# Four graph layers on a 4096x4096 adjacency: alternating sweeps in 512x512 tiles, and (A h) W in three layers

### What is the reference?

```python
h = jnp.maximum(_layernorm(x, axis=-1), 0.0);  x = x + _L0_gnn_ref(h, adj, W0, b0)   # relu(An @ (h @ W0) + b0)
h = jnp.maximum(_layernorm(x, axis=-1), 0.0);  x = x + _L1_gnn_ref(h, adj, W1, b1)   # hyperbolic
h = jnp.maximum(_layernorm(x, axis=-1), 0.0);  x = x + _L2_gnn_ref(h, adj, W2, b2)   # (An @ h) @ W2.T + b2
h = jnp.maximum(_layernorm(x, axis=-1), 0.0);  x = x + _L3_gnn_ref(h, adj, W3)       # relu(adj @ (h @ W3))

# layers 0 and 2:  A = adj + I;  D = 1/sqrt(sum(A, axis=1));  An = A * D[:, None] * D[None, :]
# layer 1:  t = logmap0(proj(mobius_add(proj(mobius_matvec(W1, h)), bias)));  s = adj @ t
#           xt = relu(logmap0(proj(expmap0(s))));  out = proj(expmap0(xt))
```

### What was edited?

The sweeps are planned as one list of 256 tiles, in an order that alternates. The last tiles of one layer and the first of the next are interleaved: where chunks of the new layer's s are known, the sums of a slab begin as a `part`, are copied to `part`, and join the slab's `end` sum later. Every tile is loaded whole (128x2048) into one of seven slots for each layer that uses it, and split anew; `res` and `diag` go, and upper row blocks for the row sums come as 28 pieces of the same size. In layers 0, 2 and 3 the contraction takes h itself, and W replaces the identity where the sum is turned back. The identity of A + I is added to diagonal tiles by GpSimd. There are four accumulators instead of two, two copies of `s_hi` and `s_lo`, and VectorE instead of ScalarE takes the finished sum from the accumulator. The order of each engine's steps is laid down in `PLAN`.

```diff
-RING = 7
+SLOTS = 7
+BANKS = 4
+def tile_order():
...
+    for i, c in [(5, 6), (4, 5), (4, 6), (7, 7), (6, 7), (5, 7), (4, 7)]:
+        add(i, c, (0, "end"))
...
+    for c in (7, 6, 5, 4):
+        add(1, c, (0, "end"), (1, "part"))
...
+    later.sort(key=lambda t: (-t[0], -t[1]))
+    again()
...
+    for i in range(4, SLABS):
+        add(i, i, (1, "end"))
+        for c in range(i):
+            add(i, c, (1, "end"), (2, "part"))
...
+PLAN, SLOT, BEFORE, LONG = plan()
...
-        raw = sb("raw", [P, RING, UNIT])
-        res = sb("res", [P, SLABS, 2 * UNIT])
-        diag0 = sb("diag0", [P, 2 * UNIT])
-        diag1 = sb("diag1", [P, 2 * UNIT])
+        raw = sb("raw", [P, SLOTS, TILE])
...
+            for n in LOADS:
+                old = BEFORE[n]
+                if old is not None and old[0] == "tile":
+                    sp.wait_ge(lo_ready, 2 * old[1] + 2)
...
+                sp.dma_start(raw[:, SLOT[n], :], src).then_inc(landed[SLOT[n]], 16)
...
-                nc.scalar.copy(rows(s_hi, slab), rows(s_next, slab)).then_inc(s_hi_ready, 1)
+                        nc.scalar.copy(rows(s_hi[layer % 2], i), h[p % 2][:]).then_inc(s_hi_ready, 1)
...
+                    if has_part(layer, i):
+                        dve.wait_ge(parted, count("ACT", "part", layer, i))
+                        nc.vector.tensor_tensor(o_sb[p % 2][:], part[:, i, :], bank[:], ALU.add).then_inc(summed, 1)
+                    else:
+                        nc.vector.tensor_copy(o_sb[p % 2][:], bank[:]).then_inc(summed, 1)
...
-                    last = nc.tensor.matmul(o_ps[:, k, :], src(k), ident[:], is_transpose=True, start=k == 0,
+                        last = nc.tensor.matmul(to[:, k, :], src[:, k * P:(k + 1) * P], w[:, layer, :], start=k == 0,
+                                                stop=k == TILES - 1)
...
-                    last = nc.tensor.matmul(m_ps[:, k, :], hT[:, k * P:(k + 1) * P], w[:, layer, :],
...
+                        last = nc.gpsimd.tensor_tensor(spot, spot, ident[:], ALU.add)
+                    last.then_inc(eye_added, 1)
```

More of the change, by code:

```diff
@@ L33 @@
 SERIES = [1.0 / 11, 1.0 / 9, 1.0 / 7, 1.0 / 5, 1.0 / 3]
[L40 to L79, removed]
@@ L82 @@
[L82 to L101, removed]
@@ L104, in split_order @@
[L104 to L118, removed]
@@ L138 @@
[L138 to L153, removed]
@@ L156 @@
[L156 to L179, removed]
+HELD = 4
@@ new lines, in tile_order, with add, again, first @@
+def tile_order():
+    tiles, later = [], []
+    def add(i, c, *jobs, sums=False):
+        tiles.append((i, c, jobs[:1], sums))
+        if len(jobs) > 1:
+            later.append((i, c, jobs[1:], False))
+    def again():
+        tiles.extend(later)
+        later.clear()
+    def first(i):
+        return (0, "part" if i < HELD else "end")
+    for i in range(SLABS):
+        for c in range(i - 1):
+            add(i, c, first(i), sums=True)
+        if i:
+            add(i - 1, i - 1, first(i - 1))
+            add(i, i - 1, first(i), sums=True)
+    for i, c in [(5, 6), (4, 5), (4, 6), (7, 7), (6, 7), (5, 7), (4, 7)]:
+        add(i, c, (0, "end"))
+    for i in (3, 2):
+        for c in range(LAST, i, -1):
+            add(i, c, (0, "end"))
+    for c in (7, 6, 5, 4):
+        add(1, c, (0, "end"), (1, "part"))
+    for c in (3, 2):
+        add(1, c, (0, "end"))
+    for c in (7, 6, 5, 4, 3, 2):
+        add(0, c, (0, "end"), (1, "part"))
+    add(0, 1, (0, "end"))
+    for c in (3, 2):
+        add(1, c, (1, "part"))
+    later.sort(key=lambda t: (-t[0], -t[1]))
+    again()
+    for i in (2, 3):
+        for c in range(LAST, i, -1):
+            add(i, c, (1, "part"))
+    add(6, 7, (1, "part"))
+    add(0, 1, (1, "end"))
+    add(0, 0, (1, "end"))
+    add(5, 7, (1, "part"))
+    add(1, 1, (1, "end"))
+    add(1, 0, (1, "end"))
+    add(5, 6, (1, "part"))
+    add(4, 7, (1, "part"))
+    for c in (2, 1, 0):
+        add(2, c, (1, "end"))
+    add(4, 6, (1, "part"))
+    add(4, 5, (1, "part"))
+    for c in (3, 2, 1, 0):
+        add(3, c, (1, "end"))
+    for i in range(4, SLABS):
+        add(i, i, (1, "end"))
+        for c in range(i):
+            add(i, c, (1, "end"), (2, "part"))
+    later.sort(key=lambda t: t[1])
+    again()
+    for i in (3, 2, 1):
+        for c in range(i):
+            add(i, c, (2, "part"))
+    for i, c in [(6, 6), (5, 5), (5, 6), (4, 4), (4, 5), (4, 6), (7, 7), (6, 7), (5, 7), (4, 7)]:
+        add(i, c, (2, "end"))
+    for i in (3, 2, 1, 0):
+        add(i, i, (2, "end"))
+        for c in range(LAST, i, -1):
+            add(i, c, (2, "end"), (3, "part"))
+    again()
+    for i in (4, 5, 6):
+        for c in range(LAST, i, -1):
+            add(i, c, (3, "part"))
+    for i in range(SLABS):
+        for c in range(i, -1, -1):
+            add(i, c, (3, "end"))
+    return tiles
@@ new lines, with tile_at, piece_segments @@
+TILE_ORDER = tile_order()
+SWEEP0 = 1 + max(g for g, t in enumerate(TILE_ORDER) if t[3])
+UNITS = 2 * len(TILE_ORDER)
+def tile_at(i, c, layer):
+    return next(g for g, t in enumerate(TILE_ORDER) if t[:2] == (i, c) and layer in [j for j, _ in t[2]])
+def piece_segments(i):
+    m = LAST - i
+    wide = m * SLAB
+    cuts = sorted({k * TILE for k in range(m + 1)} | {e * wide for e in range(TILES + 1)})
+    pieces = [[] for _ in range(m)]
+    count = [0] * TILES
+    for a, b in zip(cuts, cuts[1:]):
+        e, k = a // wide, a // TILE
+        pieces[k].append((e, count[e], a - k * TILE, b - k * TILE))
+        count[e] += 1
+    assert max(count, default=0) <= SEGMENTS
+    return pieces
@@ new lines, with load_order @@
+PIECES = [piece_segments(i) for i in range(SLABS)]
+BY_VECTOR = {(i, k) for i, n in ((0, 2), (1, 2), (2, 1)) for k in range(1, 3 * n, 3)}
+def load_order():
+    loads = []
+    for i in range(SLABS):
+        below = [("tile", tile_at(i, c, 0)) for c in range(i)]
+        above = [("piece", i, k) for k in range(len(PIECES[i]))]
+        own = [("tile", tile_at(i, i, 0))]
+        row = []
+        while below or above:
+            if below:
+                row.append(below.pop(0))
+            if above:
+                row.append(above.pop(0))
+        at = max(0, len(row) - 2) if i < LAST else len(row)
+        loads += row[:at] + own + row[at:]
+    done = {n for n in loads}
+    return loads + [("tile", g) for g in range(len(TILE_ORDER)) if ("tile", g) not in done]
@@ new lines, with banks @@
+LOADS = load_order()
+RUNS = {}
+for _g, (_i, _c, _jobs, _) in enumerate(TILE_ORDER):
+    for _layer, _tag in _jobs:
+        RUNS.setdefault((_layer, _i, _tag), []).append(_g)
+RUN_ORDER = sorted(RUNS, key=lambda run: (RUNS[run][0], run[0]))
+def banks():
+    out, holder = {}, [None] * BANKS
+    for run in RUN_ORDER:
+        ends = [-1 if h is None else RUNS[h][-1] for h in holder]
+        b = ends.index(min(ends))
+        assert ends[b] < RUNS[run][0], run
+        out[run] = (b, holder[b])
+        holder[b] = run
+    return out
@@ new lines, with post_no, group_of, has_part @@
+BANK = banks()
+FINISH = [[run[1] for run in sorted((r for r in RUNS if r[0] == layer and r[2] == "end"), key=lambda r: RUNS[r][-1])]
+          for layer in range(LAYERS)]
+GROUPS = [(6, 2), (4, 2), (2, 2), (0, 2)]
+def post_no(layer, i):
+    return layer * SLABS + FINISH[layer].index(i)
+def group_of(i):
+    return next(q for q, (s0, width) in enumerate(GROUPS) if s0 <= i < s0 + width)
+def has_part(layer, i):
+    return (layer, i, "part") in RUNS
+FIRST_LANDS, TILE_LANDS, LANDS_AFTER = 16.0, 2.5, 5.0
@@ new lines, with count, lap, pieces_done @@
+PLAN, SLOT, BEFORE, LONG = plan()
+def count(engine, name, *which):
+    return [s for s in PLAN[engine] if s[0] == name].index((name, *which)) + 1
+def lap(n):
+    laps = 1
+    while BEFORE[n] is not None:
+        n, laps = BEFORE[n], laps + 1
+    return laps
+def pieces_done(engine, i):
+    return sum(s[0] == "piece" and s[1] <= i for s in PLAN[engine])
+def eyes_done(g):
+    return count("POOL", "eye", g)
+def uses(layer, c):
+    return 2 * max(g for g, t in enumerate(TILE_ORDER) if t[1] == c and layer in [j for j, _ in t[2]]) + 2
@@ L271, in build @@
         d_ready = sem("d_ready")
-        o_turned = sem("o_turned")
+        parted = sem("parted")
+        summed = sem("summed")
+        turned = sem("turned")
         relu_ready = sem("relu_ready")
-        post_step = [sem(f"post_step{n}") for n in range(LAYERS)]
         post_raised = sem("post_raised")
+        post_pow = sem("post_pow")
+        post_step = sem("post_step")
+        post_scaled = sem("post_scaled")
         post_tanh = sem("post_tanh")
+        x_step_done = sem("x_step_done")
         x_ready = sem("x_ready")
@@ L339, in steps_after @@
-        def steps_after(after, layer, slab, u):
-            n = layer * SLABS + slab - 1
-            if isinstance(slab, int) and slab == 0:
-                if layer == 2:
-                    after(n - 1, LAST - 1, u + UNITS_PER_SLAB, AT_HYP, layer)
```

(241 more changed lines are left out.)

1051 lines of the change are left out of this document (407 added, 644 removed).

### Where does the old version spend its time?

The page is one execution under the profiler, slowest core; times in us unless marked ns, Lnnn a source line. Parts: engine busy times, 40 slices in busy tenths (PEclk is TensorE's granted clock), DMA queues, the critical chain, the costliest instruction groups (busy, mean ns, idle before and its releaser), DMA issues.

```text
span 1008.7 us, 14157 instructions
## 1 busy us (share of the span) xinstructions
PE 872.3 (86%) x3928; PEld 696.9 (69%) x3928; DVE 819.5 (81%) x1486; ACT 756.9 (75%) x1300; POOL 131.5 (13%) x115
## 2 busy tenths in 40 slices
PE   1177898999998875988889897999999999999998
PEld 0156676877776664766667675787777778888886
DVE  3266779887999987878878878888888889998996
ACT  3977875565799867887777887777777788777775
POOL 1011110000143222021222112000000010000000
PEclk9998999999999988999999999999999999999999
DMA  8998886775364553777777776688888888999993
GB/s 342 360 365 345 336 315 226 263 248 199 123 210 144 174 185 126 290 259 261 255 269 265 276 270 209 232 295 289 299 290 292 288 276 290 352 331 357 351 332 141
DMA packets 74257, 270.55 MB, mean 268 GB/s; under 512 B 8032, under 2 KB 8160, under 8 KB 74080
## 3 DMA queue, kind: packets, MB, share of 16 engines
q1 hardware_dynamic: 73056, 267.88, 75.1%
q10 hardware_dynamic: 1152, 2.10, 0.5%
HBM read 267.85 MB, written 2.10 MB: 268 GB/s over the span
## 4 chain that ended last, share of the span: by engine, by line
PE 43%; DVE 25%; ACT 13%; issue 11%; POOL 5%; DMA 1%; DVEq 0%; ACTq 0%; POOLq 0%; SPq 0%
PE acc L1016 13%; DVE lo L648 13%; PE acc L1018 12%; PE acc L1017 12%; ACT hi L423 5%; ACT raw L564 3%; PE m_ps L1053 2%; ACT h L443 2%; PE row_ps L1022 2%; POOL ln_scale L1189 2%; DVE stats L714 2%; DVE diag L662 1%; DVE o_sb L913 1%; POOL rstd L1185 1%; DVE o_sb L912 1%
## 5 line engine op out<-in xcount | busy, mean ns | idle before, releaser
L648 DVE TENSOR_TENSOR lo<-raw,hi 128x1024 fp32r<-128x1024 f32 x434 | 519.8, 1222 | 97.8 <-ACT hi L423 85.4
L423 ACT CAST hi<-raw 128x1024 fp32r<-128x1024 f32 x434 | 448.3, 1051 | 95.3 <-PE acc L1018 77.1
L1016 PE MATMUL acc<-hi,s_hi 128*128 128x512 f32 x1024 | 420.5, 411 | 79.1 <-DVE lo L648 78.4
L1018 PE MATMUL acc<-hi,s_lo 128*128 128x512 f32 x1024 | 406.0, 397 | 0.0
L1017 PE MATMUL acc<-lo,s_hi 128*128 128x512 f32 x1024 | 405.7, 396 | 0.0
L1016 PEld LDWEIGHTS acc<-hi,s_hi 128*128 128x128 f32 x1024 | 195.7, 191 | 147.0 <-DVE lo L648 63.8
L1018 PEld LDWEIGHTS acc<-hi,s_lo 128*128 128x128 f32 x1024 | 195.9, 191 | 43.3
L1017 PEld LDWEIGHTS acc<-lo,s_hi 128*128 128x128 f32 x1024 | 196.4, 192 | 36.6
L443 ACT ACTIVATE h<-x,ln_bias,ln_scale 128x128 f32<-128x128 f32 (+1 forms) x128 | 52.7, 483 | 58.2 <-POOL ln_bias L1191 50.7
L1189 POOL TENSOR_TENSOR ln_scale<-var_eps,minus_half 128x4 f32<-128x4 f32 x24 | 35.7, 1488 | 341.9 <-DVE minus_mean L725 326.7
L648 DVE TENSOR_TENSOR lo<-res,hi 128x1024 fp32r<-128x1024 f32 x64 | 76.1, 1221 | 5.0 <-ACT hi L423 3.9
(11 more groups left out here) (124 smaller groups left out, 629.0 us busy)
## 6 DMA issues: line engine op xcount, KB each, us to landing
raw<-adj_units SPq DMA_DIRECT2D x434, 512.0 KB, 4.9
raw<-adj_row_units SPq DMA_DIRECT2D x42, 512.0 KB, 5.8
res<-adj_units SPq DMA_DIRECT2D x8, 1024.0 KB, 7.8
diag<-adj_units SPq DMA_DIRECT2D x7, 1024.0 KB, 9.7
x<-x_rows SPq DMA_DIRECT2D x1, 2048.0 KB, 7.7
out_rows<-x ACTq DMA_DIRECT2D x8, 256.0 KB, 6.2
w<-weights SPq DMA_DIRECT2D x1, 256.0 KB, 7.9
bias<-biases SPq DMA_DIRECT2D x1, 192.0 KB, 8.0
```

Of the source, the lines that this page charges most:

```text
L423: nc.scalar.copy(hi[:, slot:slot + 1, :] if len(src.shape) == 3 else hi[:, slot, :], src).then_inc(hi_ready, 1)
L648: last = nc.vector.tensor_tensor(ls, src, hs.bitcast(FP32), ALU.subtract)
L1016: nc.tensor.matmul(acc[bank][:], s_hi[:, j, :], a, start=first and t == 0, stop=False)
L1018: last = nc.tensor.matmul(acc[bank][:], s_lo[:, j, :], a, start=False, stop=last_unit and t == 1)
```

### What were the times without the change?

| | before |
|---|---|
| median of three runs | 1012.79 us (1012.17 to 1013.15) |
| span of the profiled execution | 1008.7 us |
| PE busy | 872.3 us (86%) |
| DVE busy | 819.5 us (81%) |
| ACT busy | 756.9 us (75%) |
| POOL busy | 131.5 us (13%) |
| read from memory | 267.85 MB, 268 GB/s over the span |

### What was predicted before the run?

Loading was to bound the first pass, ending near 200 us; then VectorE's 678 us, above loading's 649 us floor, with 7% idle gave 727 us. Together about 927 us, range 890 to 980.

### What happened to the run time?

New time over old: 1.0651, so slower.

The changed kernel took 1078.42 us (median, 1074.64 to 1082.16), the one before 1012.48 us in the same runs: a ratio of 1.0651, with a 95% interval of 1.0622 to 1.0681. It is 66 us slower; 927 us was forecast. The profiled execution spans 1078.6 us.

A forecast was written before the change was run, and what follows sets the result against it.

The forecast's parts named there:

- counts of work: Whole kernel: TensorE 810 us instead of 872, ScalarE about 30 us lower, VectorE unchanged near 820, 298 MB read instead of 268.
- account of waits: Behind the first pass: no sweep waits for a whole layer; 7% idle allowed, as three engines and loads stand within 5%.
- 727 us: All behind the first pass: 440 half tiles left, VectorE's 678 us with 7% idle allowed.
- bound by loading, 64 transfers at 356 GB/s: First pass: 67 MB take 188 us, so it ends near 200 us with 72 half tiles done instead of 53.
- every accumulator is now summed there: VectorE: fewer row additions but all accumulator sums, so its work stays unchanged near 820 us.
- No sweep waits for a whole layer any more: Layer changes: partial sums of the next layer start on slabs already finished.
- 7% idle: Behind the first pass: allowance on VectorE's 678 us, giving 727 us.
- VectorE's 678 us: Behind the first pass: 440 half tiles at 1.222 us plus about 140 us of other VectorE work.
- Loading as a floor: Behind the first pass: 220 tiles at 2.95 us each take at least 649 us.
- the way to slower: Later sweeps become bound by loading, three adding some 17 us each less PE savings; about 1035 us, slower given 0.08.
- about 172 us of loading: A later sweep before the change, against 189 us for all 64 tiles at 356 GB/s after it.
- the fixed order of the queues blocks at the layer changes: Layer changes: every queue blocks there as before; part of the way to about 1035 us, slower given 0.08.

### Why was the prediction wrong?

The prediction was 927 us and faster; the measured time is 1078 us and slower. Its counts of work were good for VectorE (823.5 us busy, 820 predicted), ScalarE (733.1, about 727) and the bytes (300 MB read, 298). TensorE was put at 810 us and was busy 861.5, against 872.3 before: the estimate had no term for the row sums, 224 products with 96.7 us in all where there were 184 with 74.6. Its account of waits was wrong, and that cost the most. Of the 151 us between forecast and measurement 64 lie in the first pass, which ended at 264 us and not near 200, and 87 behind it, where 727 us were forecast. With the two alterations that are told below, taken together, 81 us of it are left, nearly all behind the first pass, and their cause stays open.

**The first pass: the main cause of the loss against the kernel before.** The prediction had it bound by loading, 64 transfers at 356 GB/s, and done near 200 us. The changed kernel loads at 260 GB/s from 25 to 180 us. Of its 512 subtractions that make `lo`, counted from 0, number 70 is the first behind this pass; it starts at 264 us, and at 239 us in the kernel before. The bandwidth was there; the loads were not in flight. The plan gives each load the slot that it believes free first, and while tiles wait to be split, twelve of 28 consecutive loads take the slot of the load just before. Each then waits until that one has landed (5 to 9 us) and been read. This is the main cause shown: with a rule that a slot's holder must be at least 5 loads older, and the same work, the kernel took 1026.5 us instead of 1078.4, the first pass loaded at 422 GB/s from 25 to 100 us, and subtraction 70 came at 209 us. With a distance of 2 it took 1051.7 us, with 233 us at subtraction 70; at a distance of 1 the rule gives the changed kernel's own plan. So the step that failed is the assumption that seven slots keep enough loads under way; the prediction took it for given and never read the order of slots that the plan gives. That 209 us is near its 200 is partly luck: from 100 to 180 us of that run TensorE is busy 80.00 of 80 us, so there the first pass is bound by TensorE and not by loading.

The same pass also shows the clock. TensorE was granted 0.83 of its clock on average from 100 to 180 us in the changed kernel, where it was busy 52.8 of 80 us with gaps for `lo`, and 1.00 with the slots apart, where it was busy all 80 us. Part of the 52 us is that. TensorE's busy time for the same 3680 instructions is 861.5 us in the one and 854.7 us in the other, so I estimate some 7 us; no run separated it.

**The end of a slab.** The prediction called VectorE's load unchanged, with "every accumulator is now summed there" as a remark on busy time. The place of that sum was a cost that it put at nothing. The sum waits in VectorE's queue for the last product of the slab, so no new `lo` is made meanwhile, and TensorE's next instruction is the turn, which waits for the sum: 34 us of idle time ahead of 32 turns. With these steps planned 3 us later the idle time was 13 us and the kernel took 1063.1 us. The kernel before had the copy on ScalarE and the turn behind further products. With this and the slots 5 loads apart together the kernel took 1008.3 us, so the two gains add, and the change as a whole is then worth 0.3% against the kernel before.

**"No sweep waits for a whole layer any more", with 7% idle.** This failed too. The forecast for all behind the first pass was VectorE's 678 us and 7% on top; the changed kernel took 814 us there, 20% on top, and with both alterations still 798 us, 18%. From subtraction 70 to the last one it is then 788 us, against 761 in the kernel before. Numbers 140 to 320 are 11 us shorter than before, so alternating sweeps do give something, but 70 to 140 (into layer 1, hyperbolic steps) takes 189 us against 169, and 320 to 384 (the end of layer 2) takes 116 against 101.

In 70 to 140 no engine is full: VectorE is busy 151 us in it with both alterations and 152 in the kernel before, so 20 us more are spent standing. TensorE's idle time there is 53 us, of which 18 end with a `lo` and 35 with steps of a layer change (`s_lo`, hT, h and the slab sums); before it was 33 us, 24 of them for `lo`. In 320 to 384 VectorE is nearly full. The windows of all engines (length, busy PE, PEld, DVE, ACT, POOL, then PEclk, DMA, GB/s), first of the kernel before, then with both alterations:

```profile
718.80:819.90 101.10, 99.14 (x460) 80.41 (x459) 87.77 (x133) 77.39 (x94) 8.34 (x8) 1.00 0.85 291
697.50:813.00 115.50, 98.22 (x439) 76.71 (x439) 105.36 (x184) 79.74 (x99) 32.59 (x32) 1.00 0.77 289
```

VectorE has 105.36 us of work there where it had 87.77. The new order of tiles lets the slabs of layer 2 end close together: the scaling with the bias, four instructions for each slab, is there 28 times where it was 16. So here the forecast missed work that bunches, and not only waits. No run tests either reading. A fifth buffer for hi and lo, at the price of a load slot, gave 997.4 us but did not shorten the two stretches in sum (305.0 against 304.4 us). That chains of dependent small steps make 70 to 140 long, and VectorE's work 320 to 384, is argued, not shown.

**Loading as a floor, and as the way to slower.** 220 tiles at 2.95 us each were put as a floor of 649 us, and later sweeps bound by loading as the way to 1035 us. Both are wrong. From 900 to 930 us the changed kernel loads at 402 GB/s, 2.6 us a tile, with TensorE busy 30.00 of 30 us. With only half of each tile's columns loaded in layers 1 to 3 the time was 1080.4 us, no shorter. (A later sweep before the change, put at about 172 us of loading, is 56 tiles and 165 us at the same 356 GB/s.) The prediction's other reason for a slower kernel, that the fixed order of the queues blocks at the layer changes, was the right kind of cause, but where it was shown it acted in the first pass and at slab ends. The Trainium skill, "Perfetto Trace Analysis", section "Optimization Strategy", says that a gap that repeats can mean too little buffer memory for the next tile. Here TensorE's gaps repeated for want of a free slot (27 of the 80 us from 100 to 180), and the same seven slots in another order took them away.

### What carries over to other kernels?

A pool of buffers is as deep as the distance between a load and the one whose place it takes: list that distance for every load, as a planner that takes what is free first can chain all loads through one buffer while the rest are held. A sum at the end of an accumulation should stand in its queue behind a few steps of the next one, and the instruction that needs it further behind still. Busy times bound a kernel from below; where engines run fixed queues, the forecast has to follow the order of waits around each shared step.

### What was not expected of the hardware?

Loads of 1 MB with 8 KB rows ran at 420 to 422 GB/s in four slices of some 26 us in a row, once each load took a slot at least 5 loads old, where the kernel before, with 0.5 MB and 4 KB rows, peaked at 365 in such a slice. Size and the number of loads in flight changed together, so neither is shown to be the cause. The Trainium skill, "DMA: Bandwidth & Descriptors", section "Specifications", gives about 358 GB/s from memory per core; its section "Bandwidth" has 425 GB/s measured for 16 MB with the other core idle. The 422 GB/s lie by the second, above the first, and the prediction's 356 GB/s was no limit.

After a standstill of 12.27 us TensorE's products start 0.43 us apart, and from 47.16 us on 0.23 us apart, nearly the ratio of its two clock levels (1.2 and 2.4 GHz). The granted clock that the profile gives for 43 to 47 us is 1.00 all the same, so that the clock slowed these products is not shown. Later the two go together: after a wait of 3.31 us at 397 us the products are again 0.43 us apart, and the granted clock from 398 to 402 us is 0.57; from 402 to 410 us it is 1.00, and they are 0.23 us apart. The timeline of the changed kernel for the first case:

```profile
42.91 0.77 PE L1022 MATMUL acc<-hi,s_hi 128*128 128x512 f32 x1 [12.27 <-DVE s_lo L945]
...
46.03 0.63 PE L1024 MATMUL acc<-lo,s_hi 128*128 128x512 f32 x1
...
46.45 0.63 PE L1025 MATMUL acc<-hi,s_lo 128*128 128x512 f32 x1
...
47.16 0.39 PE L1024 MATMUL acc<-lo,s_hi 128*128 128x512 f32 x1
...
47.39 0.39 PE L1025 MATMUL acc<-hi,s_lo 128*128 128x512 f32 x1
```
